# Expert weights into their fixed buffer: a transfer issued by SyncE in place of VectorE's copy

### Which function is being tuned?

```python
x = layernorm(x + attention(x))            # weights with LoRA, batch norm on q, k, v, causal softmax
logits = ln(x) @ router_w.T + router_b
topw, topi = top_k(softmax(logits), 2)     # 8 experts, normalised gates
def expert(W1, B1, W2, B2):                # W1 512x128, W2 128x512
    h = gelu(ln(x) @ W1.T + B1)
    return h @ W2.T + B2
out = sum over the token's 2 experts of gate * expert(x)
x = layernorm(x + out)
```

### What was edited?

VectorE's copy of the first weights and its look-up of the expert are taken out. SyncE, right behind each tile's gather, waits until the buffer is free, reads the expert's number and issues a transfer of 256 KB (128 rows of 2 KB) from `w1T` to `w1c`, up to four tiles ahead. Its arrival is counted by one semaphore per buffer.

```diff
--- before.py
+++ after.py
@@ -322,8 +322,8 @@
         s_ix = sem("s_ix")
 
 
-        s_gt, s_gts, s_w1s, s_h, s_hs, s_yy, s_ys = [sem(n) for n in (
-            "s_gt", "s_gts", "s_w1s", "s_h", "s_hs", "s_yy", "s_ys")]
+        s_gt, s_gts, s_h, s_hs, s_yy, s_ys = [sem(n) for n in ("s_gt", "s_gts", "s_h", "s_hs", "s_yy", "s_ys")]
+        s_w1s = [sem(f"s_w1s{i}") for i in range(XR)]
 
 
 
@@ -412,6 +412,10 @@
                 wait(sp, s_ix, j - XR + 1)
                 row = sp.value_load(tab_row[0:1, bass.ds(j, 1)], min_val=0, max_val=DUMMY + (E - 1) * P)
                 sp.dma_start(xg[:, slot], queue[bass.ds(row, P), :]).then_inc(s_xg[slot], 16)
+                wait(sp, s_h, j - XR + 1)
+                expert = sp.value_load(tab_e[0:1, bass.ds(j, 1)], min_val=0, max_val=E - 1)
+                sp.dma_start(w1c[:, slot, :], w1T[:, bass.ds(expert, 1), :].rearrange("p a h -> p (a h)")
+                             ).then_inc(s_w1s[slot], 16)
 
             sp.wait_ge(s_pad, 1)
             sp.wait_ge(s_pad2, 1)
@@ -814,7 +818,7 @@
                 if known is None or 0 <= known - 1 < NTILE:
                     j, s = k - 1, (q - 1) % 2
                     pe.wait_ge(s_gts, j + 1)
-                    pe.wait_ge(s_w1s, j + 1)
+                    pe.wait_ge(s_w1s[(q - 1) % XR], (use * 2 + (q // XR if q % XR else q // XR - 1)) * 16 + 16)
                     wait(pe, s_hs, j - 1)
                     for h in range(HC):
                         last = mm(bank[2 + s][:, h * P:(h + 1) * P], w1c[:, (q - 1) % XR, h * P:(h + 1) * P],
@@ -1292,16 +1296,6 @@
             pg.settle()
 
 
-            AHEAD = 2
-
-            def fetch_w1(k, q):
-                e = v.value_load(tab_e[0:1, bass.ds(k, 1)], min_val=0, max_val=E - 1)
-                wait(v, s_h, k - XR + 1)
-                v.tensor_copy(w1c[:, q % XR, :], w1T[:, bass.ds(e, 1), :].rearrange("p a h -> p (a h)")
-                              ).then_inc(s_w1s, 1)
-            for k in range(AHEAD):
-                fetch_w1(k, k)
-
             def result_rows(k, q, use):
                 v.wait_ge(s_xg[q % XR], (use * (YR // XR) + q // XR) * 16 + 16)
                 wait(v, s_yo[q], use * 16)
@@ -1309,10 +1303,7 @@
                                        in1=xg[:, q % XR, P + 1:P + 2], op0=ALU.is_equal,
                                        op1=ALU.add).then_inc(s_ix, 1)
 
-            def ffn_step(k, q, use, known):
-                fetch_w1(k + AHEAD, q + AHEAD)
-                result_rows(k, q, use)
-            run_steps(v, ffn_step, NTILE0, YR, YR, 0)
+            run_steps(v, lambda k, q, use, known: result_rows(k, q, use), NTILE0, YR, YR, 0)
 
             def add_rows(n, k):
                 for t in range(TPB):
@@ -1379,8 +1370,6 @@
             v.wait_ge(s_x1, NB)
             for i in range(NTILE - NTILE0):
                 j = NTILE0 + i
-                if j + AHEAD < NTILE:
-                    fetch_w1(j + AHEAD, j + AHEAD)
                 result_rows(j, j % YR, j // YR)
                 n, second = divmod(i - LAG - 1, 2)
                 if 0 <= n < FIN:
```

### Where does the old version spend its time?

The page is one execution under the profiler, slowest core; times in us unless marked ns, Lnnn a source line. Parts: engine busy times, 40 slices in busy tenths (PEclk is TensorE's granted clock), DMA queues, the critical chain, the costliest instruction groups (busy, mean ns, idle before and its releaser), DMA issues.

```text
span 570.5 us, 17112 instructions
## 1 busy us (share of the span) xinstructions
PE 479.0 (84%) x4047; PEld 448.3 (79%) x4048; DVE 309.7 (54%) x1523; ACT 352.1 (62%) x967; POOL 323.7 (57%) x383
## 2 busy tenths in 40 slices
PE   5984999998988746969999999999999988888600
PEld 5783788887877634969999999999999978778500
DVE  1877689888889864212222222222224365566676
ACT  2343699888888641636666666666666665666586
POOL 5265017777777777775444444444444545555675
PEclk9996899999999755989999999999999998999955
DMA  9962001111111222332222222222224244344375
GB/s 240 301 194 77 1 9 57 54 53 57 52 52 56 74 72 82 98 99 76 66 66 66 69 65 66 65 65 66 65 67 126 83 122 130 108 133 140 108 209 141
DMA packets 68093, 53.22 MB, mean 93 GB/s; under 512 B 10962, under 2 KB 62322, under 8 KB 68050
## 3 DMA queue, kind: packets, MB, share of 16 engines
q1 hardware_dynamic: 56944, 33.73, 22.0%
q0 software_dynamic: 8640, 17.97, 9.5%
q10 hardware_dynamic: 2466, 1.07, 0.8%
HBM read 28.43 MB, written 24.31 MB: 92 GB/s over the span
## 4 chain that ended last, share of the span: by engine, by line
PE 44%; DVE 17%; issue 8%; ACT 5%; DMA 5%; POOL 3%; SPq 3%; DVEq 2%; ACTq 0%; POOLq 0%
PE bank L820 19%; PE bank L830 18%; DMA xT<-queue 3%; PE bank L813 3%; DVE x_all L1168 2%; DVE st L1192 2%; DVE ix L1184 1%; POOL ybuf L565 1%; ACT w_rows L840 1%; DVE x_all L1320 1%; POOL r L571 1%; PE bank L827 1%; DVE w_rows L1159 1%; DVEq L1298 1%; DMA xT<-ybuf 1%
## 5 line engine op out<-in xcount | busy, mean ns | idle before, releaser
L565 POOL DMA_INDIRECT ybuf<-xT,yrow x142 | 138.2, 973 | 143.6 <-ACT xT L840 112.0
L820 PE MATMUL bank<-xT 128*128 128x128 f32 x1136 | 155.9, 281 | 6.0 <-ACT xT L840 3.6
L554 POOL DMA_INDIRECT queue<-w_rows,pos_i x128 | 124.2, 970 | 62.9 <-issue 36.9
L830 PE MATMUL bank<-w2T,xT 128*128 x1136 | 159.9, 284 | 0.0
L1300 DVE COPY xT<-w1T 128x512 f32 x142 | 61.8, 436 | 172.0 <-PE bank L820 158.3
L820 PEld LDWEIGHTS bank<-xT 128*128 128x128 f32 x1136 | 140.8, 195 | 9.8 <-ACT xT L840 5.4
L830 PEld LDWEIGHTS bank<-w2T,xT 128*128 128x128 f32 x1136 | 140.3, 194 | 1.8
L958 ACT ACTIVATE xT<-bank 128x512 f32<-128x512 f32 x142 | 85.1, 599 | 49.7 <-PE bank L820 49.4
L840 ACT ACTIVATE xT<-bank,one_col 128x128 f32<-128x128 f32 x142 | 52.0, 367 | 86.1 <-PE bank L813 83.9
L840 ACT ACTIVATE xT<-bank,zero_col 128x128 f32<-128x128 f32 x142 | 51.1, 360 | 0.7 <-PE bank L830 0.7
L813 PE MATMUL bank<-ident,xT 128*128 128x128 f32 x142 | 40.5, 285 | 11.9 <-DMA xT<-queue 11.7
(11 more groups left out here) (229 smaller groups left out, 854.9 us busy)
## 6 DMA issues: line engine op xcount, KB each, us to landing
xT<-queue SPq DMA_DIRECT2D x142, 66.0 KB, 1.8
xT<-ybuf SPq DMA_DIRECT2D x32, 256.0 KB, 3.0
xin<-L_attn_x SPq DMA_DIRECT2D x16, 256.0 KB, 4.7
w_rows<-L_ffn_w SPq DMA_DIRECT2D x16, 256.0 KB, 4.5
out<-x_all SPq DMA_DIRECT2D x32, 128.0 KB
ybuf<-xT,yrow POOLq DMA_INDIRECT x142
queue<-w_rows,pos_i POOLq DMA_INDIRECT x128, 2.3
queue<-xin SPq DMA_DIRECT2D x2, 528.0 KB, 4.8
```

Source lines behind the costliest of these rows:

```text
L554: pool.indirect_dma_start(out=queue, out_offset=bass.IndirectOffsetOnAxis(pos_i[:, q, t, c:c + 1], 0), in_=xh[:, q, t, :], in_offset=None) ...
L565: pool.indirect_dma_start(out=ybuf, out_offset=bass.IndirectOffsetOnAxis(yrow[:, q:q + 1], 0), in_=ysb[:, q, :], in_offset=None).then_inc( ...
L820: last = mm(bank[2 + s][:, h * P:(h + 1) * P], w1c[:, (q - 1) % XR, h * P:(h + 1) * P], xgT[:, s, :], start=True, stop=True)
L830: last = mm(bank[4 + s][:, 0:P], hs[:, s, h, :], w2T[:, bass.ds(e, 1), h, :].rearrange("p a d -> p (a d)"), start=False, stop=(h == HC - 1))
```

### What were the times without the change?

| | |
|---|---|
| time, median of 3 | 574.05 us (570.28 to 574.37) |
| the profiled execution's own time | 572.25 us |
| its span | 570.5 us |
| TensorE matmul busy | 479.0 us (84%) |
| VectorE busy | 309.7 us (54%) |
| ScalarE busy | 352.1 us (62%) |
| GpSimd busy | 323.7 us (57%) |
| mean granted TensorE clock | 0.927 |
| chain that ended last, largest | PE 44%, DVE 17%, issue 8%, ACT 5%, DMA 5% |
| L1300, the copy of the weights | 142 x 436 ns = 61.8 us |

### What happened to the run time?

New time over old: 1.180, so slower.

The kernel with the change takes 676.87 us (median of 10; 675.21 to 678.16), the kernel before 574.15 us (median of 10). The ratio is 1.180, 95% interval 1.178 to 1.183: 103 us slower. One of the ten executions of the kernel before took 1266.57 us; it is not in the ratio and does not move the median. The profiled execution has a span of 675.9 us against 570.5.

A forecast was written before the change was run, and what follows sets the result against it. SyncE was taken as the bound: from 218.5 us, 28 + 10 + 216 + 108 + 16 us put the last gather near 596 instead of 530.4, 66 us more than 574, giving 640; predicted 638 us, range 612 to 664.

The forecast's parts named there:

- TensorE sets the pace at 2.0 us per tile in the steady stage: Steady stage: matmuls start 2.01 us apart, VectorE's copy of 0.43 us only waits, so removing it frees nothing there.
- SyncE becomes the bound and loses its lead: SyncE per tile: 2.6 us in the loop, 2.3 us outside, above TensorE's 2.0 us; its four-tile lead is gone.
- The 12 early tiles and the pads: Start of SyncE's sum, from 218.5 us: 12 early tiles at 2.3 us make 28 us, pads 10 us.
- A loop tile costs 2.6 us: SyncE's loop: 1.39 + 1.15 + 0.1 us per tile, 83 tiles making 216 us.
- three gathers from which the loop tile was priced: SyncE's loop before the change: three gathers issued unhindered in 3.12 us, taken as 1.39 us apart.
- a third threshold: SyncE's loop: one more computed threshold per tile, given as 0.15 us more.
- The last 47 tiles cost 2.3 us each: Unrolled last part on SyncE: 47 tiles at 2.3 us make 108 us.
- some 35 result loads and stores: Last part on SyncE: 0.43 to 0.5 us each, 16 us together.
- The 40 us behind the last gather stay: End of the kernel: the 40 us after the last gather's issue remain unchanged.
- the last stage's waits: Last stage: VectorE's relief may shorten waits by a few us; 256 KB ahead of each gather may lengthen them.
- The strongest way to the other side: SyncE overlaps load and issue, within 2.0 us per tile; VectorE's relief gives 566 us; faster by over 1% had 0.04.

### Why was the prediction right in direction and too low in size?

The main cause, shown: SyncE became the bound. It runs its instructions in order, and with a second look-up and a second issue per tile it needs 2.81 us for a loop tile and 3.11 us for one of the last, where TensorE needs 2.0 and the last part took 2.53. Leaving out only the look-up of the expert's number, with the same 256 KB still transferred for each tile, brought the time from 676.9 to 576.5 us (one run); adding only the look-up to the kernel before cost 4 us (577.65 against 573.56). With either alone SyncE stays at TensorE's pace, 2.04 and 2.07 us per loop tile; with both it does not.

- TensorE sets the pace at 2.0 us per tile in the steady stage, and VectorE's copy only waits for it. Right: in the kernel before TensorE was busy for all of the 60 us from 330 to 390 us, and in the kernel with the copy gone, the transfer kept and SyncE's look-up left out its matmuls still started 2.00 us apart, against 2.01. Where SyncE sets the pace the copy costs nothing either: with it put back beside the transfer the kernel took 677.7 us.
- SyncE becomes the bound and loses its lead. Right: its waits for buffers to come free fell from 93.5 us to 3.2 us, and its share of the chain that ended last rose from 3% to 35%. On this kind of bound the Trainium skill, Perfetto Trace Analysis, section What "DMA-bound" means, has the case of an issuing sequencer whose track is solid DMA slices, and recommends large descriptors. The trace agrees that the sequencer was the limit and not the DMA engines, which moved more, 192 against 140 GB/s, in the faster kernel without the look-up. But the track was not solid DMA slices: the issues took 0.85 us of some 2.6 us per tile, the look-ups and register work more. Larger rows were no cheaper to issue: 128 rows of 2 KB took 0.50 us, and so did 128 rows of 512 B. No run had fewer rows.
- The 12 early tiles and the pads: expected to end at 256.5 us, ended at 258.2. Nearly right, 2 us short.
- A loop tile costs 2.6 us. This step was too low. The loop handles four tiles in a pass. Three of the four took 2.65 us (medians 2.77, 2.62 and 2.56), as forecast; the fourth step, across the end of a pass, took 3.34. About 0.4 us of the difference is the branch with its register work, 0.3 us a register load that starts some 1.2 us behind the start of the transfer's issue and took 0.56 us, not 0.27. The three gathers from which the loop tile was priced all lay within one pass, so its end was in no term. The forecast also spoke of 0.15 us for a third threshold and added 0.1, which changes little. 83 tiles took 233.5 us, not 216: 17 us missed.
- The last 47 tiles cost 2.3 us each, and some 35 result loads and stores 0.43 to 0.5 us each. Only 46 steps lie between the gather of tile 95 and the last one, so this sum was one tile, 2.3 us, too long, and the stage held 33 result loads and stores. A tile with neither took 2.4 us, nearly as forecast. But a result load or store put 0.9 us on its tile (3.33 against 2.4): its issue took 0.60 us behind the weights' transfer, where it took 0.43 before, and the load of the next row number 0.56 us in place of 0.27. The stage took 143 us, not 124: 19 us missed.
- The 40 us behind the last gather stay. Right: 41.0.

So the failed step is the pricing of SyncE's instructions at their undisturbed durations, and without the end of the loop pass: a loop tile at 2.6 us where it took 2.81, a result load or store at under 0.5 us where it cost 0.9. The last gather came at 634.9 us, not 596, and the time at 677 us, not 638. Of these 39 us some 12 are the traffic's: with only a quarter of the columns transferred, 64 KB in place of 256 KB, the kernel took 664.8 us (one run), and the slow register loads fell from 0.56 to 0.28 us. The others have their places in the trace, but no run took them away by themselves. A slower load behind a large transfer stood in no term; the forecast named only that the transfer might lengthen the last stage's waits.

The strongest way to the other side was that SyncE overlaps its load with the issue before it. It does not: in the trace of the kernel after, load, register work, issue, load, register work and issue follow one another with gaps of about 0.05 us.

On the price of a register load, the Trainium skill, DMA: Bandwidth & Descriptors, section Latency and other measured facts, gives a floor of about 600 ns. The trace does not agree: on SyncE the load from `tab` (TENSOR_LOAD in the profile) took 0.27 us at the median, and 0.53 to 0.59 us where it started some 1.2 us behind the start of the issue of a 256 KB transfer.

### What carries over to other kernels?

An engine that only issues transfers shows no busy time, so add up its own loads, register work and issues per tile and hold the sum against the tile time of the engine that sets the pace; its waits for free buffers (here 93.5 us in all) are the slack that an addition may use. Below that pace added work costs nearly nothing; above it, once the lead is used up, every tile pays the excess: the look-up alone cost 4 us, the transfer alone about as much, both together 103 us. Price an engine's loop by a whole pass with its branch, and not by steps within a pass (2.65 us against 3.34). An address that must be looked up at run time cost more of the issuing engine here (0.75 to 0.8 us) than the transfer's issue itself (0.5 us), so moving a copy of 0.43 us from an engine with slack to this queue was no saving.

### What did the hardware show that was not expected?

- A transfer from on-chip memory to on-chip memory took 0.50 us to issue with 128 rows of 2 KB and 0.50 us with 128 rows of 512 B; a gather of 128 rows of 528 B took 0.35 us. The size of a row does not explain the difference.
- A register load from on-chip memory took 0.27 us at the median. The 51 that started 1.18 to 1.27 us behind the start of the issue of a transfer of 256 KB took 0.53 to 0.59 us, those 0.78 to 0.81 us behind it 0.27 us. With a transfer of 64 KB the load in the first place took 0.28 us at the median, 0.40 at most.
- With the look-up left out and the transfer kept, the DMA engines' share of 0.59 at 192 GB/s in the steady stage did not delay the gathers enough to cost TensorE anything: it was busy for all 60 us of the stretch.
